# One Trainium2 core, a Mamba pair and a mixture of experts: the log table set is loaded ahead of softplus, ScalarE's pieces get steps of their own, and the steps are laid out anew

## The chip, the cores and the metric

The kernel runs on one core of one Trainium2 chip. The metric is device time in microseconds (us). A core has five instruction queues that run on their own and meet at semaphores: TensorE (PE; its weight loads are listed as PEld), VectorE (DVE), ScalarE (ACT), GpSimd (POOL) and SyncE (SP, which here only issues DMAs). Each executes its instructions in program order.

## What is computed

The input x is 4 x 1024 tokens of 256 values. After a layer norm, two Mamba blocks (one on the sequence, one on the reversed sequence) and a mixture of 8 experts (each token to its two best, 1280 slots an expert) are added to x:

```
xi, z  = split(x @ in_w)                      # 512 + 512 columns
xi     = silu(conv4(xi) + conv_b)
dt,B,C = split(xi @ xproj_w, [16, 32])
delta  = softplus(dt @ dt_w + dt_b)
h[t]   = exp(delta[t] * A) * h[t-1] + (delta[t] * xi[t]) * B[t]      # 16 states a channel
y[t]   = sum_n h[t] * C[t];   out = ((y + xi * Dp) * silu(z)) @ out_w
expert: g, u = split(w12 @ row);  w3 @ (silu(g) * u), weighted and added to its token
```

## The kernel before

The work is cut into units of 512 tokens (HALF) and one direction; four units make a batch element, four batch elements the whole. In a unit the scan covers 16 states x 4 channel tiles; it is run in four iterations of 16 steps (STEPS), so that 64 iterations make the loop. In step s of an iteration

- ScalarE makes the decay `exp(delta * A)` for one state and channel tile (128 x 512) into a PSUM bank: ps_a0 and ps_a1 in turn, but ps_x in the step named `third` (7 before). It may start when the scan two steps back has ended; the one in ps_x does not wait for a scan.
- GpSimd makes the product `duT * B` for two steps at once (bm, line 722); its own count j runs from 0 to 7 an iteration.
- VectorE runs the scan itself (line 1686), and then the addition of an older state to y (line 1699), which reads that state turned by TensorE.
- TensorE turns those states (line 1357), four steps behind the scan, in two buffers: the turn of a step waits until the addition two steps back is done.

Around this every iteration carries three more jobs, cut into pieces: the Mamba front of a later unit (xi, conv, u2, proj, v, softplus, delta, du, c, y: here called *pro*; absent in the last four iterations), the Mamba back of an earlier unit (z, its tanh, gate, turn of y, out_w, add to the output: *epi*; absent in the first four) and one block of 160 expert slots (gather, turn, four gate and four up products, four hidden products on GpSimd, down, rows, scatter). Each engine goes through its 16 steps in program order. The tables PE_AT, ACT_AT, DVE_AT and POOL_AT (lines 77 to 82) say in which step a piece is issued, behind the step's scan work. A number under 0 is a step of the iteration before, one from 16 a step of the one after; GpSimd's numbers count j.

The pieces that matter here, with their lines: v (1187) writes `dt @ dt_w + dt_b` into ps_q; softplus is Abs (851), Exp (853), Ln (857) on ScalarE in place, then delta (1586) on VectorE, which reads ps_q once more. z (1215) overwrites ps_q, so it waits for delta. tanh_g (900, 901) takes a gate product out of ps_m0, once as Tanh and once halved; times_up (1613) on VectorE and times_gate (639) on GpSimd follow. ybT_out, rows_turn (1296) and ybr_out (915) bring the expert's rows to where GpSimd's scatter (693) adds them to the output; gate_y (630) multiplies y with silu(z), and yg_turn (1235) turns it.

ScalarE has one table set active at a time. The program names none; the compiler puts a load (ACT_TABLE_LOAD) ahead of a function that is not in the active set. Its instructions are listed at the line of the function that needs it.

Of the kernel before, what the change touches and what calls it, by code (L numbers as in the profile page):

```python
# [23 lines left out]
ALU = mybir.AluOpType  # L24
# [49 lines left out]

PE_AT = dict(zlast=3, xi=-6, conv=(-1, 1), proj=3, v=5, c=4, y=17, z=7, turn=13, out=(14, 15), slots=2,
             gate=(6, 8, 11, 13), up=(10, 11, 13, 15), down=(16, 19, 20, 21), rows=22)
ACT_AT = dict(zlast=4, xi=-5, conv=-2, tanh=2, proj=4, c=5, softplus=7, log=7, y=18, z=9, turn=13, out=17, slots=6,
              gate=(8, 11, 12, 16), down=22, rows=25, third=7)  # L80
DVE_AT = dict(zlast=5, u2=2, delta=7, z=9, up=(9, 11, 13, 15))
POOL_AT = dict(halo=2, du=(7, 7), gated=6, hidden=(6, 7, 8, 9), gather=-5, accum=10, scatter=13)


def mixed_block(nc, x, ln_g, ln_b, routerT, w12T, w3T, mamba, const, out):

    ctx = ExitStack()
    with ctx:
# [57 lines left out]
        def ex_of(s):  # L146

            return ps_x if s == ACT_AT["third"] else ps_a[s % 2]
# [449 lines left out]
        def _(eng):  # L598
# [108 lines left out]
            for part in range(SCATTERS):  # L707
                eng.wait_ge(s_scat[part], SCATTERED)

            def iteration(before, now, after):  # L710
                if now and isinstance(now.q, int) and now.q == 0:
                    held(du_done, 2 * now.g + 2 * TT)
                for j in range(2 * NPI):
                    if now:
                        b, uu, q, g, _, _ = now
                        n, half = j // 2, j % 2
                        if j == 0:
                            held(bbc_in, g * 16 + 16)

                        if j or not (isinstance(g, int) and g == 0):  # L720
                            held(scan_done, g * 16 + 2 * j)
                        eng.tensor_tensor(bm[j % 2][:], duT[uu % 2][:, 2 * half:2 * half + 2, :],  # L722
                                          bbc[:, bass.ds(q % 2, 1), n, :].broadcast_to([P, 2, H]),
                                          ALU.mult).then_inc(b_ready, 1)
                    if j == 0 and before:
                        save(before, NPI - 1)
                    if j in (3, 5, 7) and now:
                        save(now, (j - 3) // 2)
                    near = [2 * j, before, now, after]
                    it = due(2 * POOL_AT["gather"], *near)  # L730
                    if it:
                        gather_rows(it.g)
                    it = due(2 * POOL_AT["accum"], *near)
                    if it and it.epi:
                        add_tile(it.b, it.uu - 1, it.q, it.g - TT, it.g * 32)
                    it = due(2 * POOL_AT["scatter"], *near)
                    if it:
                        add_rows(it.g, (it.g - TT + 1) * 16 if it.epi else 0)
                    for i, step in enumerate(POOL_AT["hidden"]):
                        it = due(2 * step, *near)  # L740
                        if it:
                            times_gate(it.g, i)
                    it = due(2 * POOL_AT["halo"], *near)
                    if it and it.pro:
                        d = DIR[(it.uu + 1) % UNITS]
                        move_halo(d, it.g + TT)
                        if it.uu % 2 == 0 and isinstance(it.q, int) and it.q == TT - 1:

                            held(halo, it.g + (TT + 1))
                            zero_halo(DIR[(it.uu + 2) % UNITS])  # L750
                    for i, step in enumerate(POOL_AT["du"]):
                        it = due(2 * step, *near)
                        if it and it.pro:
                            make_du((it.uu + 1) % UNITS, it.q, it.g + TT, i)
                    it = due(2 * POOL_AT["gated"], *near)
                    if it and it.epi:
                        gate_y((it.uu - 1) % UNITS, it.q, it.g - TT, first_g(it.b, it.uu) * NS + STT0)
# [13 lines left out]
        def _(eng):  # L771
# [41 lines left out]
                eng.activation(xi[:, :, lo:lo + P], ps_x[:, :].rearrange("p (e t) -> p e t", e=ET), ACT.Copy)\  # L813
                   .then_inc(xi_sb, 1)

            def conv_now(d, ps):

                held(xi_sb, ps + 1)
                for e in range(ET):
                    ins = eng.activation(cv[:, e, :], cv[:, e, :], ACT.Identity,  # L820
                                         bias=cv_b[d][:, e:e + 1], scale=cv_w[d][:, e, HALO:HALO + 1])
                ins.then_inc(tap_now, 1)

            def tanh_conv(ps):
                held(tap, ps + 1)
# [17 lines left out]
                eng.activation(c_t[uu % 2][:, bass.ds(pro_tt(uu, q), 1), :].rearrange("p a n -> p (a n)"),  # L843
                               ps_x[:, P + RANK:P + BROW], ACT.Copy).then_inc(c_done, 1)

            def softplus_out(ps):

                flat = ps_q[:, :].rearrange("p (e t) -> p e t", e=ET)
                held(v_mm, ps + 1)
                held(d_done, ps)  # L850
                eng.activation(sp[:], flat, ACT.Abs).then_inc(sp_step, 1)
                held(sp_step, ps * 3 + 1)
                eng.activation(sp[:], sp[:], ACT.Exp, scale=-1.0).then_inc(sp_step, 1)

# [41 lines left out]
            def tanh_g(g, i):  # L896
                held(g_mm, g * 4 + (i + 1))
                if i >= 2 or not (isinstance(g, int) and g == 0):
                    held(hm_done, g * 4 + (i - 1))
                eng.activation(tg[i % 2][:], ps_m[0][:, 0:2 * CH], ACT.Tanh, scale=0.5).then_inc(tg_done, 1)  # L900
                eng.activation(gs[i % 2][:], ps_m[0][:, 0:2 * CH], ACT.Copy, scale=0.5).then_inc(gs_done, 1)  # L901

            def ybT_out(g):
# [26 lines left out]
            def conv_first(ps):  # L930
                if ps == 0:
                    eng.wait_ge(s_w[0], 16 * 8)
                conv_now(0, ps)

            root(0, 0)
            normed(0)
# [16 lines left out]
            c_out(0, 0, 0)  # L953
            second(1)
            normed(4)
            softplus_out(0)
            exp_of(0)
            normed(5)
            softplus_log(0)
# [16 lines left out]
            exp_of(1)  # L976
            second(4)
            xi_out(0, 2)
            softplus_out(1)
            softplus_log(1)  # L980
            conv_first(2)
            y_init(0, 1, 1, None)
            tanh_conv(2)
            proj_out(2)
            softplus_out(2)
            softplus_log(2)
            second(5)
            c_out(0, 2, 2)
# [3 lines left out]
            y_init(0, 2, 2, None)  # L992
            tanh_conv(3)
            proj_out(3)
            softplus_out(3)
            softplus_log(3)
            c_out(0, 3, 3)
            second(7)
# [3 lines left out]
                eng.wait_ge(s_neg[d], 2)  # L1002
            eng.wait_ge(taps_out, 32)

            def iteration(before, now, after):
                if now and isinstance(now.q, int) and now.q == 0:
                    held(d_done, now.g + TT)
                for s in range(STEPS):
                    if now:
                        b, uu, q, g, _, _ = now  # L1010
                        n, e = s // ET, s % ET

                        if s == ACT_AT["third"]:
                            if now.pro:
                                held(c_done, g + (TT + 1))
                        elif s > 1 or not (isinstance(g, int) and g == 0):
                            held(scan_done, g * 16 + (s + 1))
                        eng.activation(ex_of(s)[:, :], dT[uu % 2][:, e, :], ACT.Exp,  # L1018
                                       scale=negA[DIR[uu]][:, bass.ds(q * NPI + n, 1), e]).then_inc(a_ready, 1)
                    near = [s, before, now, after]  # L1020
                    it = due(ACT_AT["slots"], *near)
                    if it:
# [7 lines left out]
                    for i, step in enumerate(ACT_AT["gate"]):  # L1030
                        it = due(step, *near)
                        if it:
                            tanh_g(it.g, i)
                    it = due(ACT_AT["y"], *near)
                    if it and it.pro:
                        y_init((it.uu + 1) % UNITS, it.q, it.g + TT, it.g - TT if it.epi else None)
                    it = due(ACT_AT["xi"], *near)
                    if it and it.pro:
                        xi_out(DIR[(it.uu + 1) % UNITS], it.g + TT)
                    it = due(ACT_AT["conv"], *near)  # L1040
                    if it and it.pro:
                        conv_now(DIR[(it.uu + 1) % UNITS], it.g + TT)
                    it = due(ACT_AT["tanh"], *near)
                    if it and it.pro:
                        tanh_conv(it.g + TT)
# [3 lines left out]
                    it = due(ACT_AT["c"], *near)  # L1049
                    if it and it.pro:  # L1050
                        c_out((it.uu + 1) % UNITS, it.q, it.g + TT, first_g(it.b, it.uu) * NS + STT0)
                    it = due(ACT_AT["softplus"], *near)
                    if it and it.pro:
                        softplus_out(it.g + TT)
                    it = due(ACT_AT["log"], *near)
                    if it and it.pro:
                        softplus_log(it.g + TT)
# [25 lines left out]
        def _(eng):  # L1083
# [174 lines left out]
            def gate_or_up(w, g, i, up):  # L1258

                eng.wait_ge(xbT_sb, g + 1)  # L1260
                if not up:
                    eng.wait_ge(gs_done, g * 4 + i)
                    if i == 0:
                        eng.wait_ge(ybT_sb, g)
                else:
                    eng.wait_ge(tu_done, g * 4 + i)
                    if i == 0:
                        eng.wait_ge(ybr_sb, g)
# [7 lines left out]
            def down(w, g, i):  # L1276

                k = i // 2
                if i == 0:
                    eng.wait_ge(gs_done, g * 4 + 4)  # L1280
                if i < 2:
                    eng.wait_ge(hm_done, g * 4 + (2 * i + 2))
# [509 lines left out]
```

## Time and profile before

| | us |
|---|---|
| median of 3 runs (2533.09 to 2534.38) | 2534.17 |
| the profiled execution | 2533.89 |
| its span, first to last instruction | 2532.2 |
| TensorE busy (products) | 2253.5 (89%) |
| VectorE busy | 2177.6 (86%) |
| GpSimd busy | 2060.5 (81%) |
| ScalarE busy | 1634.8 (65%) |
| mean granted TensorE clock | 0.952 |

The span has some 162 us ahead of the loop of 64 iterations and 26 us behind it. A busy time is the union of an engine's instructions; instructions that follow each other closely overlap a little in the trace, so that the distance from start to start is a little under a duration. In a row, "[2.19 <-issue]" is idle time of the engine ahead of the instruction and what ended it.

### The profile page before, as it was taken

How to read it: one execution, taken by the hardware profiler on the slowest of the kernel's cores; microseconds unless marked ns; L12 is line 12 of the kernel's file. 1: busy time of each engine (PE TensorE's matmuls, PEld its weight loads, DVE VectorE, ACT ScalarE, POOL GpSimd, SP SyncE). 2: the span in 40 equal slices, each digit the busy share in tenths (PEclk: the TensorE clock that was granted, in tenths of full speed). 3: DMA queues.
4: the chain of work that ended last, by engine and by line, in shares of the span. 5: the costliest groups of instructions: out<-in, count | busy, mean ns of one | idle time of the engine just before them, and what ended most of it. 6: DMA issues, size and time to landing. Idle time of an engine off the chain costs nothing.

```text
span 2532.2 us, 58381 instructions
## 1 busy us (share of the span) xinstructions
PE 2253.5 (89%) x16144; PEld 2055.5 (81%) x16144; DVE 2177.6 (86%) x2862; ACT 1634.8 (65%) x3169; POOL 2060.5 (81%) x1672
## 2 busy tenths in 40 slices
PE   6659899999999999899898999989999999998887
PEld 5548888888888888888888888888888888898776
DVE  7339899988998998989988899888989889898896
ACT  6446666666666666666765666666666666666553
POOL 1757788888888888888888888888888888888886
PEclk7669999999999999999999999999999999999999
DMA  5551212222222221222212222222312222121221
GB/s 183 109 166 59 73 43 51 83 50 74 65 60 59 56 84 48 62 65 80 61 34 81 51 74 65 59 51 54 92 49 62 65 77 50 47 71 33 76 50 19
DMA packets 117362, 170.42 MB, mean 67 GB/s; under 512 B 29170, under 2 KB 104818, under 8 KB 108852
## 3 DMA queue, kind: packets, MB, share of 16 engines
q1 hardware_dynamic: 87412, 138.01, 16.7%
q0 software_dynamic: 29696, 29.45, 8.2%
q8 instruction: 108, 1.77, 0.3%
q14 instruction: 146, 1.20, 0.2%
HBM read 137.56 MB, written 34.03 MB: 68 GB/s over the span
## 4 chain that ended last, share of the span: by engine, by line
PE 66%; issue 14%; POOL 8%; DVE 5%; ACT 5%; DMA 1%; POOLq 0%; DVEq 0%; ACTq 0%; SPq 0%
PE ps_m L1272 16%; PE ps_hT L1357 14%; PE ps_m L1284 9%; PE ps_x L1166 6%; PE ps_q L1215 4%; POOL bm L722 4%; PE ps_q L1243 4%; DVE hy L1686 3%; PE ps_q L1187 3%; POOL sz L630 2%; PE ps_x L1147 2%; PE ps_q L1202 2%; PE ps_x L1176 2%; PE ps_q L1235 1%; DVE hy L1699 1%
## 5 line engine op out<-in xcount | busy, mean ns | idle before, releaser
L1699 DVE SCALAR_TENSOR_TENSOR hy<-ps_hT,c_t,hy 128x512 f32<-128x512 f32 x1024 | 748.4, 731 | 80.8 <-PE ps_hT L1357 74.4
L722 POOL TENSOR_TENSOR bm<-duT,big 128x1024 f32<-128x1024 f32 x256 | 646.2, 2525 | 42.6 <-DVE hy L1686 38.4
L722 POOL TENSOR_TENSOR bm<-big 128x1024 f32<-128x1024 f32 x256 | 649.6, 2537 | 31.1 <-DVE hy L1686 28.4
L1272 PE MATMUL ps_m<-xbT,wmoe 128*128 128x160 f32 x4096 | 636.8, 304 | 13.4 <-ACT gs L901 13.4
L1686 DVE TENSOR_TENSOR_SCAN hy<-ps_a,state,bm 128x512 f32<-128x512 f32 x480 | 611.9, 1275 | 38.8 <-ACT ps_a L1018 38.1
L1357 PE MATMUL ps_hT<-cst,hy 128*128 128x128 f32 x4096 | 622.4, 280 | 23.5 <-DVE hy L1699 10.0
L1686 DVE TENSOR_TENSOR_SCAN hy<-ps_a,bm 128x512 f32<-128x512 f32 x480 | 582.6, 1214 | 61.8 <-ACT ps_a L1018 36.7
L1272 PEld LDWEIGHTS ps_m<-xbT,wmoe 128*128 128x128 f32 x4096 | 590.4, 195 | 18.4 <-issue 14.1
L1357 PEld LDWEIGHTS ps_hT<-cst,hy 128*128 128x128 f32 x4096 | 489.2, 144 | 114.3 <-issue 68.0
L1018 ACT ACTIVATE ps_a<-big,negA 128x512 f32<-128x512 f32 x480 | 328.9, 690 | 150.1 <-DVE hy L1686 147.6
L1018 ACT ACTIVATE ps_a<-dT,negA 128x512 f32<-128x512 f32 x480 | 328.8, 690 | 126.0 <-DVE hy L1686 124.0
L693 POOL DMA_INDIRECT out<-ybr,to_row x128 | 190.5, 1488 | 234.4 <-issue 224.0
L1284 PE MATMUL ps_m<-hm,wmoe 128*128 128x160 f32 x2048 | 321.2, 300 | 0.0
L639 POOL TENSOR_TENSOR hm<-tg,gs 128x320 f32<-128x320 f32 x256 | 284.3, 1111 | 6.9 <-DVE tg L1613 2.1
L1284 PEld LDWEIGHTS ps_m<-hm,wmoe 128*128 128x128 f32 x2048 | 286.5, 191 | 0.0
L1215 PE MATMUL ps_q<-in_w,xnE 128*128 128x512 f32 x240 | 150.7, 761 | 116.7 <-issue 116.7
L1166 PE MATMUL ps_x<-xi,taps 128*128 128x128 f32 x1536 | 197.5, 280 | 8.6 <-ACT ps_x L820 8.6
L1166 PEld LDWEIGHTS ps_x<-xi,taps 128*128 128x128 f32 x1536 | 188.2, 197 | 9.7 <-ACT ps_x L820 9.7
L1215 PEld LDWEIGHTS ps_q<-in_w,xnE 128*128 128x128 f32 x240 | 46.4, 213 | 164.2 <-issue 164.2
L1613 DVE SCALAR_TENSOR_TENSOR tg<-tg,ps_m 128x320 f32<-128x320 f32 x256 | 123.5, 482 | 51.6 <-PE ps_m L1272 50.0
L683 POOL DMA_INDIRECT xbr<-xf_d,from_row x128 | 123.5, 965 | 45.5 <-issue 41.2
L900 ACT ACTIVATE tg<-ps_m 128x320 f32<-128x320 f32 x256 | 108.2, 423 | 80.4 <-POOL hm L639 79.4
(157 smaller groups left out, 2920.1 us busy)
## 6 DMA issues: line engine op xcount, KB each, us to landing
big<-bT_d SPq DMA_DIRECT2D x64, 1024.0 KB, 4.8
wmoe<-in_w12T SPq DMA_DIRECT2D x64, 256.0 KB, 3.5
wmoe<-in_w3T SPq DMA_DIRECT2D x64, 128.0 KB, 3.3
xnP<-xnT_d SPq DMA_DIRECT2D x64, 128.0 KB, 4.5
xnE<-xnT_d SPq DMA_DIRECT2D x60, 128.0 KB
out<-ygT POOLq DMA_DIRECT2D x60, 128.0 KB, 3.2
taps<-taps_d SPq DMA_DIRECT2D x8, 768.0 KB, 4.3
big<-in_x SPq DMA_DIRECT2D x8, 512.0 KB, 5.7
```

Of the source, the lines that this page charges most:

```text
L639: eng.tensor_tensor(hm[:, 2 * i:2 * i + 2, :].rearrange("p f c -> p (f c)"), tu[i % 2][:], gs[i % 2][:], ALU.mult).then_inc(hm_done, 1)
L683: eng.indirect_dma_start(xbr[:, j, :], None, xf_d, bass.IndirectOffsetOnAxis(ap=from_row[:, j, 0:1], axis=0)).then_inc(xb_in, 16)
L693: eng.indirect_dma_start(out, bass.IndirectOffsetOnAxis(ap=to_row[:, j, 0:1], axis=0), ybr[:, j * D:(j + 1) * D], None, bounds_check=TOKEN ...
L722: eng.tensor_tensor(bm[j % 2][:], duT[uu % 2][:, 2 * half:2 * half + 2, :], bbc[:, bass.ds(q % 2, 1), n, :].broadcast_to([P, 2, H]), ALU.m ...
L1018: eng.activation(ex_of(s)[:, :], dT[uu % 2][:, e, :], ACT.Exp, scale=negA[DIR[uu]][:, bass.ds(q * NPI + n, 1), e]).then_inc(a_ready, 1)
L1166: ins = eng.matmul(ps_x[:, e * P:(e + 1) * P], taps[:, e * HALO + k, :], xi[:, e, off:off + P], start=False, stop=(k == HALO - 1), skip_gr ...
L1215: ins = eng.matmul(ps_q[:, :], xnE[:, k, :], in_w[d][:, k, E:2 * E], start=(k == 0), stop=(k == KD - 1))
L1272: ins = eng.matmul(ps_m[up][:, f * CH:(f + 1) * CH], w12[w][:, k, c0:c0 + P], xbT[:, k, :], start=(k == 0), stop=(k == KD - 1))
L1284: ins = eng.matmul(ps_m[0][:, k * CH:(k + 1) * CH], w3[w][:, f, k * P:(k + 1) * P], hm[:, f, :], start=(f == 0), stop=(f == FB - 1))
L1357: ins = eng.transpose(ps_hT[tt % 2][:, e * P:(e + 1) * P], h[n % 2][:, e, tt * P:(tt + 1) * P], ident)
L1686: eng.tensor_tensor_scan(h[n % 2][:, e, flip], ex_of(s)[:, flip], bm[s // 2 % 2][:, e % 2, flip], init, ALU.mult, ALU.add)\
L1699: eng.scalar_tensor_tensor(out=y[par][:, tt, :], in0=ps_hT[tt % 2][:, :], scalar=c_t[par][:, tt, bass.ds(it.q * NPI + n, 1)], in1=y[par][: ...
```

## The change

ScalarE gets an explicit load of the set `natural_log_exp_and_others` (step `logset`, 3). softplus_out, which was Abs and Exp, is cut into softplus_abs and softplus_exp; they stay together in step 7, and the Ln goes to step 8, behind the decay of that step. conv_now is cut into two pairs of instructions, tanh_g into tanh_g (Tanh) and half_g (Copy), each with a step of its own, and TensorE waits for both (tg_done and gs_done). The step tables of all four engines change; `third` goes from 7 to 9. The helpers product (GpSimd) and decay (ScalarE) only give a name to code that stood in the loop. The start-up part calls the cut pieces in the same order as before.

```diff
-PE_AT = dict(zlast=3, xi=-6, conv=(-1, 1), proj=3, v=5, c=4, y=17, z=7, turn=13, out=(14, 15), slots=2,
-             gate=(6, 8, 11, 13), up=(10, 11, 13, 15), down=(16, 19, 20, 21), rows=22)
-ACT_AT = dict(zlast=4, xi=-5, conv=-2, tanh=2, proj=4, c=5, softplus=7, log=7, y=18, z=9, turn=13, out=17, slots=6,
-              gate=(8, 11, 12, 16), down=22, rows=25, third=7)
-DVE_AT = dict(zlast=5, u2=2, delta=7, z=9, up=(9, 11, 13, 15))
-POOL_AT = dict(halo=2, du=(7, 7), gated=6, hidden=(6, 7, 8, 9), gather=-5, accum=10, scatter=13)
+PE_AT = dict(zlast=3, xi=-6, conv=(-1, 0), proj=3, v=6, c=5, y=17, z=8, turn=13, out=(15, 15), slots=1,
+             gate=(7, 9, 12, 14), up=(7, 11, 14, 15), down=(18, 18, 20, 20), rows=22)
+ACT_AT = dict(zlast=4, xi=-5, conv=(-3, 0), tanh=1, proj=5, c=6, abs=7, softplus=7, log=8, y=20, z=9, turn=13,
+              out=16, slots=5, gate=(9, 10, 13, 15), half=(9, 10, 13, 15), down=22, rows=23, third=9, logset=3)
+DVE_AT = dict(zlast=5, u2=2, delta=7, z=9, up=(8, 12, 14, 16))
+POOL_AT = dict(halo=3, du=(5, 7), gated=6, hidden=(5, 7, 8, 9), gather=-6, accum=9, scatter=12)
...
-            def conv_now(d, ps):
+            def conv_now(d, ps, i):
-                held(xi_sb, ps + 1)
-                for e in range(ET):
+                if i == 0:
+                    held(xi_sb, ps + 1)
+                for e in (2 * i, 2 * i + 1):
...
-                ins.then_inc(tap_now, 1)
+                if i == 1:
+                    ins.then_inc(tap_now, 1)
...
                 eng.activation(tg[i % 2][:], ps_m[0][:, 0:2 * CH], ACT.Tanh, scale=0.5).then_inc(tg_done, 1)
+            def half_g(g, i):
+                held(g_mm, g * 4 + (i + 1))
+                if i >= 2 or not (isinstance(g, int) and g == 0):
+                    held(hm_done, g * 4 + (i - 1))
                 eng.activation(gs[i % 2][:], ps_m[0][:, 0:2 * CH], ACT.Copy, scale=0.5).then_inc(gs_done, 1)
...
+                    it = due(ACT_AT["logset"], *near)
+                    if it and it.pro:
+                        eng.preload_act_table_set("natural_log_exp_and_others")
+                    it = due(ACT_AT["abs"], *near)
+                    if it and it.pro:
+                        softplus_abs(it.g + TT)
                     it = due(ACT_AT["softplus"], *near)
                     if it and it.pro:
-                        softplus_out(it.g + TT)
+                        softplus_exp(it.g + TT)
...
                 if not up:
+                    eng.wait_ge(tg_done, g * 4 + i)
                     eng.wait_ge(gs_done, g * 4 + i)
...
                 if i == 0:
+                    eng.wait_ge(tg_done, g * 4 + 4)
                     eng.wait_ge(gs_done, g * 4 + 4)
```

## Rows read from the trace of the kernel before

**Rows 1.** Windows (us; busy PE, PEld, DVE, ACT, POOL; clock): 52 iterations; last four.
```profile
311.90:2228.60 1916.70, 1769.52 (x12946) 1617.41 (x12945) 1719.31 (x2030) 1286.57 (x2496) 1625.73 (x1306) 0.97 0.24 63
2374.20:2506.80 132.60, 115.40 (x755) 97.15 (x753) 128.18 (x152) 68.39 (x132) 114.20 (x84) 0.99 0.16 35
```
**Rows 2.** Waits in 311.90 to 2228.60: waiter, releaser, total us, times, longest.
```profile
PE ps_q L1215 <- issue: 108.3, 52, 2.3
...
DVE hy L1686 <- ACT ps_a L1018: 66.1, 51, 1.5
...
DVE hy L1699 <- PE ps_hT L1357: 58.4, 84, 1.9
...
DVE tg L1613 <- PE ps_m L1272: 34.9, 82, 0.9
...
PE ps_q L1235 <- POOL sz L630: 31.3, 26, 1.6
```
**Rows 3.** Timeline, ScalarE, softplus: start, us, what, shapes, [idle before].
```profile
1689.29 0.60 ACT L851 ACTIVATE th<-ps_q 128x512 f32<-128x512 f32 x1
1690.01 0.63 ACT L853 ACTIVATE th<-th 128x512 f32<-128x512 f32 x1
1690.74 1.28 ACT L857 ACT_TABLE_LOAD   x1
1692.04 0.63 ACT L857 ACTIVATE th<-th 128x512 f32<-128x512 f32 x1
1692.68 1.28 ACT L1018 ACT_TABLE_LOAD   x1
1693.98 0.69 ACT L1018 ACTIVATE ps_a<-dT,negA 128x512 f32<-128x512 f32 x1
...
1695.86 0.82 ACT L915 ACTIVATE ybr<-ps_m,to_row 80x256 f32<-80x256 f32 x2
```
**Rows 4.** Timeline, VectorE, steps 7 to 9 of the same iteration.
```profile
1693.03 0.69 DVE L1586 SCALAR_TENSOR_TENSOR big<-ps_q,th 128x512 f32 x1 [0.49 <-ACT th L857]
1694.95 1.22 DVE L1686 TENSOR_TENSOR_SCAN hy<-ps_a,bm 128x512 f32<-128x512 f32 x1 [1.22 <-POOL state L675]
...
1697.03 1.21 DVE L1686 TENSOR_TENSOR_SCAN hy<-ps_a,bm 128x512 f32<-128x512 f32 x1
...
1698.81 0.68 DVE L1593 SCALAR_TENSOR_TENSOR sz<-sz,ps_q 128x512 f32<-128x512 f32 x1
1699.40 0.48 DVE L1613 SCALAR_TENSOR_TENSOR tg<-tg,ps_m 128x320 f32<-128x320 f32 x1
```
**Rows 5.** Timeline, TensorE, from one turn of y to the next.
```profile
1669.11 0.63 PE L1235 MATMUL ps_q<-cst,sz 128*128 128x128 f32 x4 [0.91 <-POOL sz L630]
...
1689.02 0.66 PE L1357 MATMUL ps_hT<-cst,hy 128*128 128x128 f32 x4
1689.52 0.60 PE L1296 MATMUL ps_m<-cst,ybT 128*80 128x128 f32 x4
1689.95 1.25 PE L1272 MATMUL ps_m<-xbT,wmoe 128*128 128x160 f32 x8
...
1693.83 1.96 PE L1215 MATMUL ps_q<-in_w,xnE 128*128 128x512 f32 x4 [2.19 <-issue]
1695.62 0.60 PE L1357 MATMUL ps_hT<-cst,hy 128*128 128x128 f32 x4
...
1705.66 0.63 PE L1235 MATMUL ps_q<-cst,sz 128*128 128x128 f32 x4 [1.12 <-POOL sz L630]
```
**Rows 6.** Timeline, GpSimd, the scatter of ybr and the product behind it.
```profile
1697.80 1.52 POOL L693 DMA_INDIRECT out<-ybr,to_row  x1 [3.11 <-issue]
...
1700.60 2.88 POOL L722 TENSOR_TENSOR bm<-duT,big 128x1024 f32<-128x1024 f32 x1
```
**Rows 7.** Timeline, TensorE, z of the next iteration.
```profile
1730.38 3.25 PE L1215 MATMUL ps_q<-in_w,xnE 128*128 128x512 f32 x4 [2.18 <-issue]
```
**Rows 8.** Busy times and granted clock during that z.
```profile
1730.38:1733.63 3.25, 3.25 (x5) 1.34 (x6) 1.22 (x1) 2.84 (x7) 0.64 (x2) 0.58 0.00 0
```

More of the change, by code:

```diff
@@ L708, in _, with product @@
                 eng.wait_ge(s_scat[part], SCATTERED)
+            def product(it, j):
+                n, half = j // 2, j % 2
+                if j == 0:
+                    held(bbc_in, it.g * 16 + 16)
+                if j or not (isinstance(it.g, int) and it.g == 0):
+                    held(scan_done, it.g * 16 + 2 * j)
+                eng.tensor_tensor(bm[j % 2][:], duT[it.uu % 2][:, 2 * half:2 * half + 2, :],
+                                  bbc[:, bass.ds(it.q % 2, 1), n, :].broadcast_to([P, 2, H]),
+                                  ALU.mult).then_inc(b_ready, 1)
             def iteration(before, now, after):
@@ L714, in iteration @@
                     if now:
[L715 to L724, printed above, removed]
+                        product(now, j)
                     if j == 0 and before:
@@ L844, in c_out, with softplus_abs, softplus_exp @@
                                ps_x[:, P + RANK:P + BROW], ACT.Copy).then_inc(c_done, 1)
-            def softplus_out(ps):
-                flat = ps_q[:, :].rearrange("p (e t) -> p e t", e=ET)
+            def softplus_abs(ps):
                 held(v_mm, ps + 1)
                 held(d_done, ps)
-                eng.activation(sp[:], flat, ACT.Abs).then_inc(sp_step, 1)
+                eng.activation(sp[:], ps_q[:, :].rearrange("p (e t) -> p e t", e=ET), ACT.Abs).then_inc(sp_step, 1)
+            def softplus_exp(ps):
                 held(sp_step, ps * 3 + 1)
@@ L932, in conv_first @@
                     eng.wait_ge(s_w[0], 16 * 8)
-                conv_now(0, ps)
+                for i in range(2):
+                    conv_now(0, ps, i)
             root(0, 0)
@@ L955, in _ @@
             normed(4)
-            softplus_out(0)
+            softplus_abs(0)
+            softplus_exp(0)
             exp_of(0)
@@ L978, in _ @@
             xi_out(0, 2)
-            softplus_out(1)
+            softplus_abs(1)
+            softplus_exp(1)
             softplus_log(1)
@@ L984, in _ @@
             proj_out(2)
-            softplus_out(2)
+            softplus_abs(2)
+            softplus_exp(2)
             softplus_log(2)
@@ L994, in _ @@
             proj_out(3)
-            softplus_out(3)
+            softplus_abs(3)
+            softplus_exp(3)
             softplus_log(3)
@@ L1003, in _, with decay @@
             eng.wait_ge(taps_out, 32)
+            def decay(it, s, third):
+                n, e = s // ET, s % ET
+                if third:
+                    if it.pro:
+                        held(c_done, it.g + (TT + 1))
+                elif s > 1 or not (isinstance(it.g, int) and it.g == 0):
+                    held(scan_done, it.g * 16 + (s + 1))
+                eng.activation((ps_x if third else ps_a[s % 2])[:, :], dT[it.uu % 2][:, e, :], ACT.Exp,
+                               scale=negA[DIR[it.uu]][:, bass.ds(it.q * NPI + n, 1), e]).then_inc(a_ready, 1)
             def iteration(before, now, after):
@@ L1009, in iteration @@
                     if now:
[L1010 to L1019, printed above, removed]
+                        decay(now, s, s == ACT_AT["third"])
                     near = [s, before, now, after]
@@ L1033, in iteration @@
                             tanh_g(it.g, i)
+                    for i, step in enumerate(ACT_AT["half"]):
+                        it = due(step, *near)
+                        if it:
+                            half_g(it.g, i)
                     it = due(ACT_AT["y"], *near)
@@ L1039, in iteration @@
                         xi_out(DIR[(it.uu + 1) % UNITS], it.g + TT)
-                    it = due(ACT_AT["conv"], *near)
-                    if it and it.pro:
-                        conv_now(DIR[(it.uu + 1) % UNITS], it.g + TT)
+                    for i, step in enumerate(ACT_AT["conv"]):
+                        it = due(step, *near)
+                        if it and it.pro:
+                            conv_now(DIR[(it.uu + 1) % UNITS], it.g + TT, i)
                     it = due(ACT_AT["tanh"], *near)
@@ L1051, in iteration @@
                         c_out((it.uu + 1) % UNITS, it.q, it.g + TT, first_g(it.b, it.uu) * NS + STT0)
+                    it = due(ACT_AT["logset"], *near)
+                    if it and it.pro:
+                        eng.preload_act_table_set("natural_log_exp_and_others")
+                    it = due(ACT_AT["abs"], *near)
+                    if it and it.pro:
+                        softplus_abs(it.g + TT)
                     it = due(ACT_AT["softplus"], *near)
                     if it and it.pro:
-                        softplus_out(it.g + TT)
+                        softplus_exp(it.g + TT)
                     it = due(ACT_AT["log"], *near)
```

## The prediction

> **What bounds the kernel now.** I read the views in this order: busy time of the main stretch, the waits there, then one iteration on ScalarE, VectorE, TensorE and GpSimd. Times are us; 64 iterations run, and "step" is one of an iteration's 16.
>
> The stretch of 52 whole iterations takes 1916.70, so 36.86 an iteration [rows 1]. VectorE is busy 1719.31 of it and TensorE 1769.52: per iteration 33.06 and 34.03. Neither is full, so something ties them together, and the waits say where. VectorE's idle time is 197.4 (3.80 an iteration). Its scans wait 66.1 for ScalarE's decay, its additions (L1699) 58.4 for TensorE's turned states, its times_up 34.9 for the up product; TensorE waits 108.3 at z (L1215) and 31.3 at the turn of the gated y (L1235), the latter for GpSimd [rows 2].
>
> One iteration shows the tie. TensorE ends v at 1689.02. ScalarE then does Abs (1689.29), Exp (1690.01), a table load of 1.28 (1690.74), Ln (1692.04), a load back (1692.68), and only at 1693.98 the decay of step 8 [rows 3]. So VectorE's delta starts at 1693.03 and its scan of step 8 at 1694.95 [rows 4]; z, which may overwrite ps_q only after delta, starts at 1693.83 after 2.19 idle [rows 5]. Behind the decay ScalarE still has a gate pair and a decay before ybr (1695.86), and GpSimd, which is in order, stands with the scatter of ybr from 1694.7 to 1697.80; its product starts at 1700.60, and the gating of y behind it lets TensorE turn y at 1705.66 [rows 3, 5, 6]. From one such turn (1669.11) TensorE runs without a stall to the end of v, 19.91; v's end to the next turn takes 16.64; together 36.55, the iteration [rows 5]. So the loop that sets the time is: TensorE from turn to v, ScalarE from v to ybr, GpSimd from scatter to gating, TensorE. Two table loads stand in it, and so does work that only waits in line behind them.
>
> **The change, part by part.** *Loads.* Of the 2.6 between Exp and the step-8 decay that two loads take [rows 3], both leave the chain: one set is fetched behind step 3's decay, and tanh's set is fetched again at step 9, behind the decay that goes to ps_x. I count two loads an iteration as before. If the set stayed good for tanh it would be one, and nothing more is gained on the path. Step 3: a decay is due two steps of VectorE after it may start (it may once the scan two steps back ends), so two steps at 1.78 less a scan of 1.21 [rows 4] less the decay's own 0.69 leave 1.66 for other pieces; the load of 1.28 fits. Cover gone, it would cost up to 1.28 an iteration. Step 9: the load is hidden by scan 8; v's end to the end of tanh_g's Tanh is 0.27 + 0.72 + 0.73 + two decays at 0.69 + Ln at 0.65 + 1.30 + at most a decay's 0.69 = 5.7, and times_up asks for it at about 5.9 (below: scan 8 starts at 4.1, and a step later). It just fits; bounds 0 to 0.5.
>
> The Trainium skill ("ScalarE: Activation LUTs", What ACT_TABLE_LOAD costs) adds to a load of 1283 ns a drain of about 1380 ns at every switch of sets. The trace agrees on the load and not on the drain: Exp ends at 1690.64, the load begins 0.10 later, Ln 0.02 after the load's end. By the page step 9 would stall times_up by some 1.2; that is a rival below. The same page's section on table sets has exp and ln together in the set named, and tanh with exp in another, which no run here shows yet.
>
> *Order.* ybr moves from step 9 to step 7, ahead of Abs, and the scatter from behind GpSimd's product 5 to behind product 4. ybr is then done near v's end; the scatter starts 1.1 later (as 1696.68 to 1697.80), holds GpSimd 2.80 (1697.80 to 1700.60), and product 5 takes at most 2.88 [rows 3, 6]: 6.8 after v. Scan 10 needs it at 8.7. GpSimd leaves the loop, and the gating of y is early.
>
> *Softplus pieces.* Abs and Exp stay at step 7, the step-8 decay goes between, Ln follows. v moves from step 5 to 6, rows_turn stays ahead of it, gate0 and up0 both come behind it and fill TensorE's wait for z. The conv is the same four instructions in two pairs, gate's halving copy keeps its place behind its Tanh: nothing. The waits added on TensorE (tg_done) are for an instruction that runs ahead of gs on the same engine: 0, at most five exposed hand-offs at 0.11, 0.5. Putting conv next to out and up at steps 15 and 0 makes a lump; I count TensorE's work in full below, so its stall of VectorE is in the sum. ps_x is now used by scan 9 instead of 7, and xi waits for that scan; TensorE reaches xi later than its end.
>
> *The new loop.* TensorE from the turn of step 14 to v's end: the measured run 19.91 without the y turn (0.50, as a state turn), plus one more state turn 0.50 and rows_turn 0.43 (1689.52 to 1689.95): 20.34 [rows 5]. Then v to scan 8: 0.27 + 0.72 + 0.73 + decay 0.69 + Ln and its hand-off 0.99 (1692.04 to 1693.03) + delta 0.69 = 4.09 [rows 3, 4]. Then VectorE from scan 8 to the addition of step 12, on which the turn of step 14 waits: five steps at 1.78 (1697.03 to 1698.81) + times_up 0.48 + silu_z 0.59 = 9.97 [rows 4]; hand-off 0.11. Sum 34.5. z would start 4.2 after v, with 3.5 of work before it (turns 0.50 + 0.50, gate and up at 1.25), so TensorE idles 0.7 there instead of 2.19. Its own road from z to the turn of step 14 (z 1.79, five turns 2.5, three gate or up products at 1.25 each with pipelining rather 1.1, xi some 2.0, y turn 0.5) is 10.0, equal to VectorE's 9.97.
>
> 60 iterations have softplus (the last four, at 33.15 [rows 1], do not). 36.86 - 34.5 = 2.36, times 60 = 142. The profiled execution took 2533.89 (span 2532.2 and 1.7 around it), 0.3 under the runs' median 2534.17, so no correction: **2392**.
>
> **Rivals.** *A, TensorE's clock eats it.* In another iteration z followed 2.18 of idle and the granted clock was 0.58 of full, the lower of the two levels (1.2 GHz) in most of it: 3.25 instead of 1.79 [rows 5, 7, 8]. If that still comes in each iteration although z's wait is 0.7, TensorE's road from z grows by 1.46 and is the longer: about 35.7, 2533.9 - 60 x 1.16 = 2464. For: TensorE is the fullest engine. Against: the low stretch stands behind a long idle time, and row 5's z behind as long a one ran at full clock.
>
> *B, a switch costs a drain* beside its load (the rule above): times_up of step 8 is late by 1.2, the loop 35.7: also 2464. Against: rows 3.
>
> *C, the change does not do what it says.* If the program puts the old set back at the next Exp, Ln fetches its set anew on the chain as now: 1.30 more, 35.8, 2533.9 - 60 x 1.06 = 2470; order and scatter still gain.
>
> *D, slower.* The scatter now stands ahead of product 5, which scan 10 needs. Its slack is 8.7 - 6.8 = 1.9. If ybr (for its rows, or the to_row fetch behind other work in SP's queue) comes later than that, each us more is a us of the loop; beyond 1.9 + 2.36 = 4.3 late the kernel is slower than before, at 6 late 34.5 + 4.1 = 38.6, 2533.9 + 60 x 1.74 = 2638. For: GpSimd already stands 3.11 at this scatter [rows 6]. Against: what delays ybr today is ahead of it on ScalarE, and that is removed.
>
> *E, nothing:* another loop of today's length shows behind this one; within 0.2%.
>
> **Chances and range.** A change under 0.2% (about 5) cannot be told from none here. Forecast 0.66; A 0.15, B 0.03, C 0.05 (all faster); D 0.07; E 0.04. So faster 0.89, same 0.04, slower 0.07. Range: low end, the loop at 33.9, if the hand-offs and the lump cost nothing beyond pitches: 2356; high end takes in A to C with 10 of unknown costs (times_up's 0.5, the waits' 0.5, partly): 2355 to 2478.
>
> **What would show it.** Right: no load between Exp and Ln; the scans' wait for decay (66.1) and z's wait (108.3) down to a third; the y turn no longer waiting for GpSimd; iterations at 34.2 to 34.9; what is left of VectorE's idle time stands at delta, the addition of step 0 and times_up. Wrong: z still at half clock in each iteration (A); a gap near 1.4 before or behind a load (B); three or four loads an iteration (C); product 5 waited for by scan 10 (D).

## The result, and the profile after

The changed kernel takes **2377.82 us** (2375.68 to 2379.39, four runs), beside 2533.63 (2532.54 to 2534.38) of the kernel before on the same chip: a ratio of 0.938, 95% interval 0.9369 to 0.9392. The forecast was 2392 in 2355 to 2478. The profiled spans are 2532.2 and 2375.0.

Windows of after, with the columns of [rows 1]: the first four iterations, the next 56, the last four.
```profile
161.80:296.50 134.70, 118.70 (x875) 111.12 (x875) 123.01 (x148) 91.60 (x176) 111.67 (x90) 0.94 0.27 82
296.50:2215.20 1918.70, 1863.91 (x13926) 1716.86 (x13926) 1824.57 (x2185) 1390.08 (x2684) 1749.13 (x1407) 1.00 0.26 66
2215.19:2348.98 133.79, 113.20 (x760) 98.24 (x759) 129.45 (x153) 69.19 (x132) 114.47 (x84) 0.99 0.17 36
```
The same three stretches of before:
```profile
161.98:311.90 149.92, 126.04 (x883) 117.75 (x882) 124.82 (x149) 92.18 (x176) 112.09 (x90) 0.89 0.24 73
311.90:2374.20 2062.30, 1903.50 (x13918) 1739.42 (x13917) 1849.50 (x2185) 1383.51 (x2683) 1750.50 (x1407) 0.97 0.23 62
```
(the last four are in [rows 1].) The 56 whole iterations went from 36.83 to 34.26 each and hold 143.6 of the 157.2 saved in the span; the first four hold 15.2; the last four lost 1.2. Busy times hardly moved: VectorE 1849.50 to 1824.57, TensorE 1903.50 to 1863.91, ScalarE and GpSimd not. What went is waiting, and 32 of TensorE's 40 are z, which takes 1.79 an iteration where it took 2.37 (rival A below).

Waits of after in 296.50 to 2215.20 (56 iterations; waiter, releaser, total us, times, longest), beside [rows 2] with 52:
```profile
POOL out L693 <- issue: 59.2, 112, 2.4
...
DVE hy L1731 <- PE ps_hT L1389: 41.9, 78, 4.3
...
PE ps_q L1245 <- issue: 28.7, 56, 0.7
...
DVE big L1618 <- ACT th L864: 23.2, 28, 0.9
PE ps_hT L1389 <- DVE hy L1718: 21.7, 56, 1.8
...
DVE dT L1618 <- ACT th L864: 18.8, 28, 0.8
...
DVE hy L1718 <- ACT ps_a L1030: 3.9, 8, 2.3
```
Per iteration z waits 0.51 where it waited 2.08, the scans' wait for decays fell from 1.27 to 0.07, times_up's for the up product (0.67) and the turn of y's for GpSimd (0.60) are gone. One wait has grown: the turn of step 12 stands 0.39 an iteration for scan 11, where it stood 0.04.

ScalarE of one iteration of after (start, us, what), to be read beside [rows 3]:
```profile
1605.32 1.28 ACT L1078 ACT_TABLE_LOAD   x1
1606.61 0.69 ACT L1030 ACTIVATE ps_a<-dT,negA 128x512 f32<-128x512 f32 x1
...
1613.72 0.83 ACT L927 ACTIVATE ybr<-ps_m,to_row 80x256 f32<-80x256 f32 x2
1614.58 0.60 ACT L855 ACTIVATE th<-ps_q 128x512 f32<-128x512 f32 x1
1615.30 0.63 ACT L860 ACTIVATE th<-th 128x512 f32<-128x512 f32 x1
1615.83 0.68 ACT L1030 ACTIVATE ps_a<-dT,negA 128x512 f32<-128x512 f32 x1
1616.45 0.62 ACT L864 ACTIVATE th<-th 128x512 f32<-128x512 f32 x1
1616.97 0.67 ACT L1030 ACTIVATE ps_x<-dT,negA 128x512 f32<-128x512 f32 x1
1617.65 1.28 ACT L907 ACT_TABLE_LOAD   x1
1618.95 0.44 ACT L907 ACTIVATE tg<-ps_m 128x320 f32<-128x320 f32 x1
```
No load stands between Abs and Ln; there are still two an iteration, at steps 3 and 9. The set fetched at 1605.32 serves the decays, Exp and Ln up to the decay at 1616.97. VectorE of the same iteration ([rows 4]): delta, scan 8, times_up, scan 11, the addition of step 12.
```profile
1617.43 0.69 DVE L1618 SCALAR_TENSOR_TENSOR big<-ps_q,th 128x512 f32 x1 [0.89 <-ACT th L864]
1618.04 1.21 DVE L1718 TENSOR_TENSOR_SCAN hy<-ps_a,bm 128x512 f32<-128x512 f32 x1
...
1619.81 0.47 DVE L1645 SCALAR_TENSOR_TENSOR tg<-tg,ps_m 128x320 f32<-128x320 f32 x1
...
1624.36 1.21 DVE L1718 TENSOR_TENSOR_SCAN hy<-ps_a,bm 128x512 f32<-128x512 f32 x1
...
1627.26 0.72 DVE L1731 SCALAR_TENSOR_TENSOR hy<-ps_hT,c_t,hy 128x512 f32<-128x512 f32 x1
```
TensorE from one turn of step 14 to the next ([rows 5]); the state turn at 1614.31 marks the end of v, as 1689.02 did:
```profile
1594.01 0.60 PE L1389 MATMUL ps_hT<-cst,hy 128*128 128x128 f32 x4
...
1614.31 0.66 PE L1389 MATMUL ps_hT<-cst,hy 128*128 128x128 f32 x4
...
1618.22 1.96 PE L1245 MATMUL ps_q<-in_w,xnE 128*128 128x512 f32 x4 [0.65 <-issue]
...
1625.69 0.65 PE L1389 MATMUL ps_hT<-cst,hy 128*128 128x128 f32 x4 [0.24 <-DVE hy L1718]
...
1628.14 0.60 PE L1389 MATMUL ps_hT<-cst,hy 128*128 128x128 f32 x4
```
GpSimd ([rows 6]): product 5 starts at 1618.57, behind both scatters, and its scan only at 1622.58.
```profile
1615.77 1.52 POOL L693 DMA_INDIRECT out<-ybr,to_row  x1 [0.91 <-issue]
1617.60 1.46 POOL L693 DMA_INDIRECT out<-ybr,to_row  x1 [0.30 <-issue]
1618.57 2.89 POOL L718 TENSOR_TENSOR bm<-duT,big 128x1024 f32<-128x1024 f32 x1
```

**The loop closes.** Follow one point round through these fences: turn 14 to v's end 20.30, to Abs 0.27, Abs to delta 2.85, delta to scan 8 0.61, scan 8 to the end of scan 11 7.53, to the turn of step 12 0.12, from there to the next turn 14 2.45; in all 34.13, this iteration's length. The means over 55 iterations, in the same order: 20.43, 0.27, 2.72, 0.61, 7.66, 0.11, 2.47; sum 34.27, measured 34.26. So nothing is missing from the chain, and each term may be tested by itself.

### The profile page after: what moved, and what is told of

The parts are those of the page before. It is cut to its first block, busy times and chain, and to the rows that moved or that the text cites. A ratio compares the mean times of both kernels' runs of the same rounds, so it can differ in the third digit from the quotient of the medians.

```text
span 2375.0 us, 59103 instructions
## 1 busy us (share of the span) xinstructions
PE 2205.7 (93%) x16144; PEld 2028.5 (85%) x16144; DVE 2152.5 (91%) x2862; ACT 1641.5 (69%) x3169; POOL 2058.7 (87%) x1672
## 4 chain that ended last, share of the span: by engine, by line
PE 51%; DVE 16%; issue 15%; POOL 9%; ACT 6%; DMA 1%; DVEq 1%; ACTq 1%; POOLq 0%; SPq 0%
PE ps_m L1303 12%; PE ps_hT L1389 11%; DVE hy L1718 9%; PE ps_m L1316 9%; PE ps_x L1196 6%; POOL bm L718 6%; DVE hy L1731 4%; PE ps_q L1273 4%; PE ps_x L1206 2%; PE ps_q L1232 2%; DVE tg L1645 1%; POOL out L693 1%; PE ps_q L1265 1%; ACT ps_a L1030 1%; ACT th L864 1%
## 5 line engine op out<-in xcount | busy, mean ns | idle before, releaser
L718 POOL TENSOR_TENSOR bm<-duT,big 128x1024 f32<-128x1024 f32 x256 | 666.6, 2605 | 8.6 <-DVE hy L1718 5.2
L718 POOL TENSOR_TENSOR bm<-big 128x1024 f32<-128x1024 f32 x256 | 663.9, 2594 | 6.8 <-DVE hy L1718 3.4
L1389 PE MATMUL ps_hT<-cst,hy 128*128 128x128 f32 x4096 | 630.3, 277 | 38.9 <-DVE hy L1718 35.3
L1303 PE MATMUL ps_m<-xbT,wmoe 128*128 128x160 f32 x4096 | 624.9, 301 | 10.3 <-ACT gs L913 6.1
L1303 PEld LDWEIGHTS ps_m<-xbT,wmoe 128*128 128x128 f32 x4096 | 573.6, 191 | 17.5 <-issue 13.0
L1389 PEld LDWEIGHTS ps_hT<-cst,hy 128*128 128x128 f32 x4096 | 479.8, 142 | 115.2 <-issue 78.2
L1316 PE MATMUL ps_m<-hm,wmoe 128*128 128x160 f32 x2048 | 300.3, 299 | 1.9 <-POOL hm L639 1.9
L1196 PEld LDWEIGHTS ps_x<-xi,taps 128*128 128x128 f32 x1536 | 191.0, 199 | 13.8 <-ACT ps_x L824 10.5
L675 POOL COPY state<-hy 128x4 f32<-128x4 f32 (+1 forms) x256 | 108.6, 424 | 76.5 <-DVE hy L1718 76.5
L832 ACT ACTIVATE th<-ps_x 128x512 f32<-128x512 f32 x64 | 38.2, 597 | 183.1 <-PE ps_x L1196 183.1
L1245 PE MATMUL ps_q<-in_w,xnE 128*128 128x512 f32 x240 | 117.0, 610 | 28.7 <-issue 28.7
```

Source lines behind the costliest of these rows:

```text
L718: eng.tensor_tensor(bm[j % 2][:], duT[it.uu % 2][:, 2 * half:2 * half + 2, :], bbc[:, bass.ds(it.q % 2, 1), n, :].broadcast_to([P, 2, H]), ...
L1196: ins = eng.matmul(ps_x[:, e * P:(e + 1) * P], taps[:, e * HALO + k, :], xi[:, e, off:off + P], start=False, stop=(k == HALO - 1), skip_gr ...
L1245: ins = eng.matmul(ps_q[:, :], xnE[:, k, :], in_w[d][:, k, E:2 * E], start=(k == 0), stop=(k == KD - 1))
L1303: ins = eng.matmul(ps_m[up][:, f * CH:(f + 1) * CH], w12[w][:, k, c0:c0 + P], xbT[:, k, :], start=(k == 0), stop=(k == KD - 1))
L1316: ins = eng.matmul(ps_m[0][:, k * CH:(k + 1) * CH], w3[w][:, f, k * P:(k + 1) * P], hm[:, f, :], start=(f == 0), stop=(f == FB - 1))
L1389: ins = eng.transpose(ps_hT[tt % 2][:, e * P:(e + 1) * P], h[n % 2][:, e, tt * P:(tt + 1) * P], ident)
```

## The experiments

Times are medians of four runs in us; a ratio is to the kernel before on the same chip, with its 95% interval; "period" is the mean length of iterations 4 to 59.

**Each part alone.** layout_alone is the changed kernel without its load:
```
-                    it = due(ACT_AT["logset"], *near)
-                    if it and it.pro:
-                        eng.preload_act_table_set("natural_log_exp_and_others")
```


> The changed kernel without its one explicit table load: the two loads come back, one between the decay of step 8 and Ln, one between Ln and the decay of step 9. Theory (the loop is TensorE from the turn of step 14 to v, ScalarE from v to delta, VectorE from scan 8 to the addition of step 12, 34.13 us by the changed kernel's rows): only the load ahead of Ln is on the chain, 1.30 us, so 35.4 to 35.6 an iteration and 2378 + 60 x 1.3 = 2456 us (2440 to 2470). Rival (the explicit load is what the change is worth, the new steps little): near 2534. Rival (ScalarE has room, the load is covered): 2378.

Measured 2476.40, ratio 0.978 (0.9759 to 0.9801), period 35.90. Its ScalarE at softplus, from the decay behind Exp on:
```profile
1687.46 0.67 ACT L1030 ACTIVATE ps_a<-dT,negA 128x512 f32<-128x512 f32 x1
1688.15 1.28 ACT L864 ACT_TABLE_LOAD   x1
1689.44 0.63 ACT L864 ACTIVATE th<-th 128x512 f32<-128x512 f32 x1
1690.09 1.28 ACT L1030 ACT_TABLE_LOAD   x1
```
and the wait of z over the whole execution:
```profile
PE ps_q L1242 <- issue: 106.7, 56, 2.2
```
Abs to delta is 4.11 on average instead of 2.72: the load ahead of Ln is back on the chain with 1.39. But z then waits 1.9 (106.7 / 56) and in some iterations runs at the lower clock (up to 1193 ns a product for 592; 1.95 a z on average instead of 1.79), and the time is 6 us above the range expected. The median iteration is 35.53 where z ran at full clock, inside the 35.4 to 35.6 expected, and 36.76 in the 13 of 56 where it did not. An estimate from these, 13 times 1.23, is 16 us: the mechanism held, and z's clock, which the expectation left out, is more than the excess.

load_alone is the kernel before with the load at its step 3 and nothing else moved:
```
+                    it = due(3, *near)
+                    if it and it.pro:
+                        eng.preload_act_table_set("natural_log_exp_and_others")
```


> The kernel before with the explicit load added in step 3 and nothing else: no load between Exp and Ln, the load back to tanh's set now behind the decay of step 8, ahead of tanh_g. Theory (before, the loop ran over ybr, GpSimd's scatter and gate_y to the turn of y): one load of 1.30 us leaves that chain, the other stays ahead of ybr: 36.8 - 1.3 = 35.5 an iteration, and a little less where z's low clock goes too: 2445 to 2460 us. Rival (scan 8's wait for its decay was the bound; both loads leave that wait, 2.6 us): near 2378.

Measured 2442.06, ratio 0.9647 (0.9626 to 0.9669), period 35.37: the load alone gives 92 of the 156 us. Of the 1.46 that its iteration is shorter, 1.32 are v's end to ybr (6.85 to 5.53) and 0.14 the end of gating to the turn of y. Its waits, whole execution (60 such iterations):
```profile
POOL out L693 <- issue: 148.3, 124, 3.7
...
ACT tg L900 <- POOL hm L639: 90.4, 64, 3.1
PE ps_q L1218 <- issue: 86.2, 56, 1.6
...
PE ps_q L1238 <- POOL sz L630: 33.3, 60, 1.9
```
GpSimd still stands for ybr, and the turn of y for GpSimd (0.56 an iteration, 60 times in 60): the loop of before, one load shorter. z waits up to 1.6 and is never slow (592 ns a product from least to median, 668 at most).

**What stands behind the load.** Two edits of load_alone test the loop over ybr and GpSimd. load_ybr_8 brings ybr one step forward, ahead of the load back to tanh's set:
```
-              gate=(8, 11, 12, 16), down=22, rows=25, third=7)
+              gate=(8, 11, 12, 16), down=22, rows=24, third=7)
```


> The kernel load_alone with ybr one step earlier on ScalarE (rows=24 for 25): behind the decay of step 8 but ahead of the table load, tanh_g and the next decay, 2.6 us sooner; GpSimd's order is as before. Theory (in load_alone the loop is turn of y to v 20.03, v to ybr 5.53, ybr 0.82, to the scatter 1.17, scatter to the end of gate_y 7.72, turn of y 0.15: 35.42 us): GpSimd's road gets 2.6 us of slack, TensorE's 0.51 us at the turn of y go and TensorE's and VectorE's own roads bind: 34.8 to 35.0 us, 2412 us (2400 to 2425). Rival (ybr is not on the loop; tanh_g, now 0.8 us later, is): 2442 or slower.

Measured 2405.94, ratio 0.9499 (0.9479 to 0.9518), period 34.69: as expected. Waits, whole execution:
```profile
POOL out L693 <- issue: 31.0, 125, 1.0
...
PE ps_q L1238 <- POOL sz L630: 4.0, 4, 1.0
```
From v's end to ybr it is 2.89 on average instead of 5.53, and the turn of y no longer waits. One piece moved ahead of a load gives 36 us.

load_gating instead brings GpSimd's gating of y from step 6 to 5 (`gated=6` to `gated=5`).

> The kernel load_alone (before, with the explicit load in step 3) with gate_y moved ahead of GpSimd's product 6 (gated=5 for 6), behind the scatter as before. Theory (in the old steps the loop runs over GpSimd: ybr, scatter, product 6, gate_y, turn of y): TensorE's wait at the turn of y, 25.6 us in 50 iterations, goes: 0.5 us an iteration, 2442 - 31 = 2411 us (2400 to 2422). Rival (GpSimd is not in the loop, VectorE or the states' turns are): 2442 within 5.

Measured 2472.30, ratio 0.9761 (0.9743 to 0.9779): slower than load_alone, the wrong sign. The turn of y no longer waits, but the first hidden product, now behind the gating, ends later, and the gate product of step 13 waits for what follows from it. Waits, whole execution (the second is 10.5, 10 times, in load_alone):
```profile
ACT tg L900 <- POOL hm L639: 161.8, 63, 4.3
...
PE ps_m L1275 <- ACT gs L901: 64.6, 69, 2.4
```

load_scatter_late (load_alone with the scatter behind a later product) and scatter_late (the kernel before, same edit):
```
-POOL_AT = dict(halo=2, du=(7, 7), gated=6, hidden=(6, 7, 8, 9), gather=-5, accum=10, scatter=13)
+POOL_AT = dict(halo=2, du=(7, 7), gated=6, hidden=(6, 7, 8, 9), gather=-5, accum=10, scatter=15)
```


> The kernel load_alone with the scatter two products later on GpSimd (scatter=15 for 13), so that product 6, the first hidden product and gate_y no longer stand behind it. load_gating was slower because the first hidden product, which it pushed back by 1.23 us, releases tanh_g and so the gate product of step 13, about when gate_y releases the turn of y. Theory (the loop in the old steps runs over ybr and GpSimd's scatter and leaves GpSimd by both roads): with neither behind the scatter TensorE's 0.5 us at the turn of y go: 2442 - 31 = 2411 us (2400 to 2422). Rival (GpSimd's work as a whole, not its order, sets the loop): 2442 or slower.

> The kernel before with the scatter two products later on GpSimd (scatter=15 for 13), its two loads left where they were. Theory (before, GpSimd's road behind the scatter sets the turn of y in about half of the iterations, by 0.6 us an iteration on the mean): 2534 - 36 = 2498 us (2485 to 2515). Rival (only the loads set the time before): 2534 within 5.

Measured 2574.42 (1.0145, 1.0119 to 1.017) and 2673.94 (1.0524, 1.0494 to 1.0554): both far off, in the same way. Waits of load_scatter_late, whole execution:
```profile
DVE hy L1689 <- POOL state L675: 109.8, 44, 7.7
POOL bm L722 <- DMA big<-bT_d: 84.7, 15, 6.3
DVE hy L1689 <- issue: 61.3, 20, 7.4
```
The scatter's 2.8 now stands ahead of product 0 of the next iteration, and the scans of step 0 wait 2.67 an iteration on average. That is 1.1 to 1.8 in most iterations and 6.3 to 7.7 in each fourth, the first of a unit. There product 0 also waits for the fetch of the unit's first B (the second line, a wait that load_alone does not have). In the program SyncE issues that fetch behind the one of to_row, which waits for the scatter to land; that this makes it late was not tried. So these two do not test the loop; they show that GpSimd has no 2.8 to spare at an iteration's end.

scatter_13 asks the same of the changed kernel (`scatter=12` to `scatter=13`), where ybr is early.

> The changed kernel with the scatter back behind product 5 (scatter=13 for 12). Theory (ybr is done early in step 7, so the scatter waits for nothing wherever it stands, and GpSimd has about 1 us of idle time to both sides): 2378 within 8 us. Rival (it is the scatter's place ahead of product 5 that took GpSimd out of the loop): 0.5 us an iteration or more, 2410 us and above.

Measured 2384.06 (0.9389, 0.9364 to 0.9414): no difference that its interval can tell. Once ybr is early, a step more or less for the scatter does not matter; the prediction had counted its move among the things that free GpSimd.

**Does a change of sets cost more than its load?** two_loads is the changed kernel with a second, useless load ahead of the one at step 3:
```
+                        eng.preload_act_table_set("exp_and_others")
                         eng.preload_act_table_set("natural_log_exp_and_others")
```


> The changed kernel with one more table load in step 3 (first the set with tanh, then the one with log), 1.30 us more on ScalarE there. Theory (the load of step 3 is covered with some 1.6 us to spare: decay 4 ends 1.6 us ahead of the latest time at which scan 4 needs it): no change, 2378 within 6 us. Rival (a switch also drains the engine for 1.38 us, or the cover is used up): 1.0 to 1.3 us an iteration, 2440 to 2456 us.

Measured 2383.78, ratio 0.9418 (0.9397 to 0.9438), period 34.30 against 34.26. Its ScalarE at step 3:
```profile
1606.67 1.28 ACT L1078 ACT_TABLE_LOAD   x1
1607.95 1.28 ACT L1079 ACT_TABLE_LOAD   x1
1609.25 0.69 ACT L1030 ACTIVATE ps_a<-dT,negA 128x512 f32<-128x512 f32 x1
```
1.28 each, back to back, and the next decay 0.02 behind the second. The interval lies just above that of the changed kernel (0.9369 to 0.9392), so the second load may cost a few us, against 77 for 60 times 1.28: ScalarE has nearly all of that room at step 3, and no gap besides the loads is seen. The profile does not name the set that is active before the first of the two, which may be the very set that it fetches; the second, and the load ahead of the Tanh at 1617.65, change it. The Trainium skill ("ScalarE: Activation LUTs", What ACT_TABLE_LOAD costs) puts a drain of about 1380 ns beside a load of 1283 at every switch to a different set; the 1283 agrees, the drain is in no row here.

**The terms of the new loop.** log_at_7 puts Ln ahead of the decay, right behind Exp (ScalarE `log=8` to `log=7`), to take 0.4 from Abs to delta.

> The changed kernel with Ln back in step 7, right behind Exp and ahead of the decay of step 8. Theory (delta waits 0.7 us for Ln, and scan 8 has its decay too early): Ln ends 0.6 us sooner, delta too, scan 8 just gets its decay; times_up of step 8 then waits some 0.35 us for tanh_g. So 0.2 to 0.4 us an iteration gained: 2378 - 60 x 0.3 = 2360 us (2352 to 2368). Rival (the wait only moves from delta to scan 8): 2378 or a little more.

Measured 2380.68 (0.9405, 0.9385 to 0.9426): nothing gained, a miss. Its Exp and Ln, and a wait in 296.50 to 2215.20:
```profile
1619.32 0.63 ACT L860 ACTIVATE th<-th 128x512 f32<-128x512 f32 x1
1620.06 0.63 ACT L864 ACTIVATE th<-th 128x512 f32<-128x512 f32 x1
...
DVE tg L1645 <- ACT tg L907: 9.3, 36, 0.3
```
Abs to delta fell to 2.33, as meant; but times_up, now earlier, waits for the Tanh behind the load of step 9, and scan 8 to the end of scan 11 grew from 7.66 to 7.96. log7_up9 adds the other half, times_up a step later:
```
-DVE_AT = dict(zlast=5, u2=2, delta=7, z=9, up=(8, 12, 14, 16))
-POOL_AT = dict(halo=3, du=(5, 7), gated=6, hidden=(5, 7, 8, 9), gather=-6, accum=9, scatter=12)
+DVE_AT = dict(zlast=5, u2=2, delta=7, z=9, up=(9, 12, 14, 16))
+POOL_AT = dict(halo=3, du=(5, 7), gated=6, hidden=(6, 7, 8, 9), gather=-6, accum=9, scatter=12)
```


> log_at_7 with times_up of step 8 moved to step 9 on VectorE (and GpSimd's first hidden product behind product 6, so that it does not wait for it). Theory (with Ln early, the wait only moved to times_up, which waits for the Tanh behind the load of step 9): the 0.37 us that delta is earlier now count: 33.9 an iteration, 2378 - 21 = 2357 us (2348 to 2366). Rival (TensorE's road from z to the turn of step 12, not times_up, kept log_at_7 at 2380): 2378.

Measured 2359.54, ratio 0.9312 (0.9296 to 0.9328), period 33.91; scan 8 to the end of scan 11 is 7.68 again. It comes out 0.8% below the changed kernel, 18 us, and the intervals do not meet: the term of softplus is on the chain, and its size is as expected. The later times_up without the early Ln was not run; the terms put the gain on Abs to delta (2.72 to 2.33).

gate2_at_11 takes the third gate product out of the stretch between the turns of steps 12 and 14 (TensorE `gate=(7, 9, 12, 14)` to `(7, 9, 11, 14)`).

> The changed kernel with the third gate product one step earlier on TensorE (11 for 12), ahead of the turn of step 12. Theory (turn 12 waits for scan 11 with TensorE idle 0.37 us an iteration; from there to v TensorE never stops, 22.9 us): 1.09 us leave that run, of which the idle time pays 0.37; after that TensorE's own road from z binds: 33.9 us, 2378 - 22 = 2356 us (2346 to 2366). Rival (VectorE is the bound at that point): 2378.

Measured 2372.77 (0.9358, 0.934 to 0.9377), period 34.19: a miss, the interval meets that of the changed kernel. Waits in 296.50 to 2215.20:
```profile
PE ps_hT L1389 <- DVE hy L1731: 19.1, 54, 0.7
...
PE ps_hT L1389 <- DVE hy L1718: 0.4, 1, 0.4
```
The wait for scan 11 is gone (21.7 to 0.4), and in its place turn 14 waits for the addition of step 12: the very link that the prediction had named. In the changed kernel turn 14 starts 0.12 behind the end of that addition, and 0.055 of this is the hand-off, as gate2_at_11 shows where it waits: the second road is 0.06 shorter, and the period fell by 0.07. The run called both is log7_up9 and gate2_at_11 together.

> log7_up9 and gate2_at_11 together. Theory: the loop is then v to z 3.4 us, z to the turn of step 14 with the work of TensorE alone 9.7 us, from there to v 20.4 us: 33.5 us an iteration, 2378 - 45 = 2333 us (2322 to 2350). Rival (each meets the same next bound): no better than the better of the two.

Measured 2357.54 (0.9298, 0.9279 to 0.9316), period 33.87: not to be told from log7_up9, and 25 us above what was expected. Its main stretch:
```profile
302.00:2200.00 1898.00, 1872.42 (x13931) 1719.34 (x13929) 1825.49 (x2186) 1397.74 (x2684) 1749.45 (x1408) 1.00 0.26 67
```
TensorE is busy 98.7% of it (1871.55, 98.6%, in log7_up9; 97.1% in the changed kernel): that is 25.6 us of idle time in 56 iterations, where the 33.5 an iteration that was expected would have left some 5. log7_up9 and both are the best versions here.

## Why the prediction was right, and where its sizes were off

*What bounds it.* The old loop was right: 20.02 (turn of y to v), 6.85 (v to ybr), 0.82 (ybr), 1.17 (to the scatter), 7.72 (scatter to the end of gating), 0.29 (to the turn) make 36.87 over 50 iterations, and load_ybr_8 showed the link over ybr to be causal. It was not the only road, though. In 30 of 56 iterations z ran in part at the low clock and took 2.87 on average; in 28 of these the turn of y did not wait for GpSimd, because TensorE itself came last ([rows 2] has that wait 26 times in 52). From v to the next v the median is 36.9 with a slow z and 36.5 with one at full clock. The forecast priced z's clock as a rival for the new loop and did not count it in the old one. load_alone has no slow z, and its turn of y waits for GpSimd each time.

*The loads.* Two an iteration, one hidden at step 3 and one at step 9, as counted; rivals B and C fall with two_loads and the two fences of ScalarE. times_up was given 0 to 0.5 for the load of step 9; no wait of it is left in the main stretch, but log_at_7 shows that the margin was only some tenths.

*v to scan 8: 4.09 forecast, 3.60 measured. This is the term that was mis-sized.* Three pieces make the 0.49. The decay between Exp and Ln was charged at its whole 0.69 on top of 0.73. The rows give Exp to decay 0.53 and decay to Ln 0.62, 1.15 in all for the 1.42 charged (-0.27). Ln straight behind Exp starts 0.74 later (log_at_7), so an independent instruction between two dependent ones cost 0.41: part of it fits into the gap that they leave. Ln to delta was taken as 0.99 from the one iteration of [rows 3, 4] and is 0.85 on average (-0.14). Delta to scan 8 is 0.61 for 0.69 (-0.08).

*Scan 8 to turn 14: 9.97 + 0.11 forecast, 10.24 measured.* The size was right and the link only half: turn 12 waits for scan 11, and from there TensorE's own work leads. The forecast had put both roads equal, 10.0 and 9.97; gate2_at_11 shows them 0.06 apart.

*Turn 14 to v: 20.34 forecast, 20.43 measured. z's idle time: 0.7 forecast, 0.51 measured.*

Together: -0.49 + 0.16 + 0.09 = -0.24, so 34.26 for 34.5. That two terms came out longer hides half of what the first was too long by, and this part of the agreement is luck. The 56 iterations saved 143.6 where 56 times 2.36 is 132.2, which is 11.4 of the miss. The first four saved 15.2 for 9.4; the granted clock there went from 0.89 to 0.94, and the cause was not tried. The last four lost 1.2 where nothing was charged.

*Rival A* (the low clock at z) did not come: 592 ns a product at the median, 668 at most, z 1.79 instead of 2.37 on average, and 1.00 granted in the main stretch for 0.97. The other side of it shows in layout_alone, where z waits 1.9 and is slow in 13 of 56 iterations. Its price was summed wrong: by the forecast's own terms, 20.34 + 4.2 + 10.0 + 1.46, the loop would be 36.0 and not 35.7, so 2482, above the range that was to take it in. *Rival D:* product 5 is not late; the scans' wait for products is 1.0 us in the main stretch.

*What would show it.* The scans' wait and z's fell as said or further, and the mean iteration is inside 34.2 to 34.9. VectorE's remaining idle time stands at delta (42.0 in 56 iterations) and at additions (41.9, some 37 of it at step 0), as named; times_up, also named, has none.

*Where the 156 us came from* depends on the order of the count: load first 92, then ybr 36, then the rest of the layout 28; or layout first 57, then the load 99. Apart the two give 92 + 57 = 149, so they hardly help or hinder each other.

## What to carry to other kernels

Follow one point of an iteration round the engines until the terms add up to the measured period; only then is a term worth a microsecond a microsecond, and only until the next road is as long. A load or a wait costs all that stands in line behind it, so look at what else its engine does next: here ybr, a copy of rows that stood behind a table load. Where two roads into one instruction are within a tenth, moving one shows only the other (log_at_7, gate2_at_11); moving both paid in log7_up9.

## What the runs showed of the hardware

- A second table load right behind a first takes 1.28 with no gap at either side (two_loads), and a set fetched at step 3 was kept for 11 us, through exponentials and the logarithm, up to the Tanh that needs another.
- On ScalarE a 128x512 instruction that depends on the one before starts 0.72 to 0.74 behind its start (Abs to Exp, Exp to Ln); the decay, which does not depend on Exp, starts 0.53 behind it, and Ln 0.62 behind the decay.
- z ran in part at the lower level of the clock, 1.2 GHz, in 30 of 56 iterations of before, behind 1.98 to 2.26 of idle ([rows 7, 8]: clock 0.58 over 3.25), and at full clock in the other 26 behind 1.98 to 2.33 ([rows 5]: 2.19, then clock 1.00 over 1.79); so the length of that wait alone does not tell which. In layout_alone it was 13 of 56, behind 1.92 to 2.17; in load_alone (1.49 to 1.60) and in the changed kernel (0.43 to 0.67) none. Where TensorE waited about 2 us, the work behind the wait was thus often longer too.
- GpSimd's products of one iteration read 2.36 to 2.89, yet behind the one of 2.89 at 1618.57 the next instruction starts 2.31 after its start, inside its record: there the record's length is not the time it costs.
